# Output network: the difference of line and gelu on GpSimd, three sure bends in place of four, one signal for each spare hinge

**Profile.** The page is one execution under the profiler, slowest core; times in us unless marked ns, Lnnn a source line. Parts: engine busy times, 40 slices in busy tenths (PEclk is TensorE's granted clock), DMA queues, the critical chain, the costliest instruction groups (busy, mean ns, idle before and its releaser), DMA issues. The chain is left out here.

```text
span 6146.8 us, 107920 instructions
## 1 busy us (share of the span) xinstructions
PE 5497.9 (89%) x31674; PEld 3582.1 (58%) x31674; DVE 4964.1 (81%) x9353; ACT 3352.9 (55%) x6537; POOL 1704.9 (28%) x3544
## 2 busy tenths in 40 slices
PE   9998999999899917999999994876758999999999
PEld 6666777777788815666666663543434444444444
DVE  8995444444699978999999996986858999999998
ACT  6664444444455505666666662221217878788787
POOL 3331000000254414566656662267350000000000
PEclk9999999999999969999999996997979999999999
DMA  4441000000355521222222221256352222221221
GB/s 137 136 136 54 0 0 0 0 0 0 110 177 176 174 91 62 74 72 72 73 76 72 72 72 35 86 183 234 117 190 88 68 84 82 69 84 66 88 84 48
DMA packets 359539, 528.54 MB, mean 86 GB/s; under 512 B 28000, under 2 KB 298080, under 8 KB 359424
## 3 DMA queue, kind: packets, MB, share of 16 engines
q1 hardware_dynamic: 323120, 401.16, 20.1%
q0 software_dynamic: 36304, 126.13, 6.0%
HBM read 298.06 MB, written 229.13 MB: 86 GB/s over the span
## 5 line engine op out<-in xcount | busy, mean ns | idle before, releaser
L1766 PE MATMUL t_fetched<-t_wpart,t_onehot 128*128 128x512 f32 x4096 | 1221.8, 420 | 35.9 <-DVE t_tout L1871 16.0
L1871 DVE SCALAR_TENSOR_TENSOR t_tout<-t_fetched,t_top,t_tout 128x1024 f32<-128x1024 f32 x896 | 1149.0, 1282 | 36.3 <-PE t_fetched L1766 5.1
L1766 PEld LDWEIGHTS t_fetched<-t_wpart,t_onehot 128*128 128x128 f32 x4096 | 691.7, 188 | 269.2 <-DVE t_tout L1871 131.2
L2704 DVE SCALAR_TENSOR_TENSOR f_line<-f_hinge,f_vec,f_line 128x1024 f32<-128x1024 f32 x512 | 655.0, 1279 | 79.4 <-ACT f_hinge L2582 48.0
L2194 PE MATMUL ts_fetched<-t_wpart,ts_onehot 128*128 128x512 f32 x1608 | 506.6, 449 | 166.0 <-ACT ts_onehot L2169 60.8
L604 PE MATMUL l_ps<-l_wih,l_x 128*64 128x128 f32 (+1 forms) x6144 | 544.6, 312 | 1.0 <-DVE l_ps L530 1.0
L572 ACT ACTIVATE l_act<-l_ps 128x128 f32<-128x128 f32 x1024 | 253.6, 276 | 526.0 <-PE l_ps L604 526.0
L2194 PEld LDWEIGHTS ts_fetched<-t_wpart,ts_onehot 128*128 128x128 f32 x1608 | 304.0, 207 | 317.3 <-DVE ts_tout L2262 187.4
L604 PE MATMUL l_ps<-l_whh,l_ht 128*64 128x128 f32 (+1 forms) x6144 | 488.2, 308 | 0.0
L2621 PE MATMUL f_psc<-f_x,f_wc 128*128 128x512 f32 x1024 | 483.1, 594 | 0.0
L2634 PE MATMUL f_pso<-f_fused,f_wd 128*128 128x512 f32 x1024 | 461.9, 594 | 23.1 <-DVE f_ox L2700 23.1
(11 more groups left out here) (388 smaller groups left out, 10761.9 us busy)
## 6 DMA issues: line engine op xcount, KB each, us to landing
t<-t_tout SPq DMA_DIRECT2D x128, 512.0 KB, 2.6
f_t<-t SPq DMA_DIRECT2D x64, 1024.0 KB, 5.3
g_adj<-in_adj SPq DMA_DIRECT2D x128, 256.0 KB, 3.2
g_adjt<-in_adjt SPq DMA_DIRECT2D x128, 256.0 KB, 2.8
t_x<-x_normalised SPq DMA_DIRECT2D x130, 128.0 KB, 2.4
g_x<-in_x SPq DMA_DIRECT2D x64, 256.0 KB, 2.8
x_kept<-g_x SPq DMA_DIRECT2D x64, 256.0 KB, 2.2
g_x<-x_kept SPq DMA_DIRECT2D x64, 256.0 KB, 2.8
```

Of the source, the lines that this page charges most:

```text
L1766: mm = pe.matmul(fetched[c % RING][:, h * CH:(h + 1) * CH], one_hot[g][:, c % GRP * P:(c % GRP + 1) * P], w_part[part][:, k, h * CH:(h + 1 ...
L1871: dve.scalar_tensor_tensor(t_out[j][:, :], column[:, :], value, t_out[j][:, :], ALU.add, ALU.max)\
L2704: dve.scalar_tensor_tensor(acc[:, :], source, column(u, "bend", k), acc[:, :], ALU.mult, ALU.add)\
```

**Starting point.**

| what | value |
|---|---|
| median of three runs | 6147.24 us |
| profiled execution, and its span | 6148.58 us, 6146.8 us |
| busy over the whole span | PE 5497.9 us (89%), DVE 4964.1 us (81%), ACT 3352.9 us (55%), POOL 1704.9 us (28%) |
| POOL busy in the last ten of the 40 slices | 0 tenths |
| chain that ended last, in the output network's lines | PE f_pso 5%, f_psc 5%, f_psg 5%; DVE f_line 2%; PE f_pst 1%; ACT f_spare 1% |
| spare bends in the stage | 224, so 14 in each block of eight rounds |
| mean granted TensorE clock | 0.958 |

**Reference program.**

```python
def _L1_ffn_ref(x, Wt, bt, sl_cvx, of_cvx, sl_ccv, of_ccv, alpha, Wc, bc, Wg, bg, Wd, bd):
    s = sigmoid(alpha)                                             # one per feature, 1024 features
    t = max(x[:, None, :] + Wt[None, :, :], axis=-1) + bt          # the tropical product
    cvx = max(t * sl_cvx + of_cvx)                                 # 8 lines per feature
    ccv = min(t * sl_ccv + of_ccv)                                 # 8 lines per feature
    trop = s * cvx + (1 - s) * ccv
    classical = gelu(x @ Wc + bc)
    g = sigmoid(x @ Wg + bg)
    fused = g * trop + (1 - g) * classical
    return fused @ Wd + bd                                         # 1024 features to 256
...
x = x + _L1_ffn_ref(_layernorm(x), ...)
```

**Modification.** VectorE's subtraction of gelu from the line goes to a new GpSimd program, which waits for the whole of gelu and for the end of the round's bends. VectorE's other two operations of the previous round come after its second bend and after its third. The number of sure hinges falls from four to three, and the former last sure hinge, which was made after the spares and released both VectorE and the transposes, is gone. Each spare hinge now signals by itself: VectorE waits for one spare at a time, and TensorE's transposes wait for the count of all spares so far. The number of spares of a tile is the hinges of its richest feature less SURE, one at least, by this line of the earlier stage, which is not edited but reads SURE:

```diff
--- before.py
+++ after.py
@@ -1092,7 +1092,7 @@
 
 
 HINGES = 2 * (PIECES - 1)
-SURE = 4
+SURE = 3
 AT_WC, AT_WG, AT_WD, AT_VEC = D, 2 * D, 3 * D, 4 * D
 AT_KNOT = AT_VEC + 2
 AT_BEND = AT_KNOT + HINGES
@@ -2438,7 +2438,7 @@
         x_in, t_in = sems("x_in0", "x_in1"), sems("t_in0", "t_in1")
         x3_in, stored = sems("x3_in", "stored")
         t_turned, c_done, g_done, cls_ready, th_ready = sems("t_turned", "c_done", "g_done", "cls_ready", "th_ready")
-        sure_ready, rest_ready, chain, chained = sems("sure_ready", "rest_ready", "chain", "chained")
+        sure_ready, spare_ready, chain, chained = sems("sure_ready", "spare_ready", "chain", "chained")
         diff_ready, gated_ready, fused_ready = sems("diff_ready", "gated_ready", "fused_ready")
         fused_used, ox_ready = sems("fused_used", "ox_ready")
         CONSTS = 6
@@ -2578,7 +2578,7 @@
 
                     wait_past(act, chained, q - 1)
                     begun = not (isinstance(q, int) and q == 0)
-                    for k in range(SURE - 1):
+                    for k in range(SURE):
                         act.activation(hinge[v][:, k, :], ps_t[:, :], ACT.Relu, bias=column(u, "knot", k))\
                            .then_inc(sure_ready, 1)
                         if begun and k == 0:
@@ -2589,9 +2589,7 @@
                     wait_past(act, chained, q)
                     with act.Fori(0, more[u]) as k:
                         act.activation(spare[:, ds(k, 1), :].rearrange("p o t -> p (o t)"), ps_t[:, :], ACT.Relu,
-                                       bias=column(u, "knot", k + SURE))
-                    act.activation(hinge[v][:, SURE - 1, :], ps_t[:, :], ACT.Relu, bias=column(u, "knot", SURE - 1))\
-                       .then_inc(rest_ready, 1)
+                                       bias=column(u, "knot", k + SURE)).then_inc(spare_ready, 1)
 
                     wait_past(act, fused_ready, q - 1)
                     gate(u, q, 0)
@@ -2603,12 +2601,13 @@
         def _(pe):
             pe.wait_ge(const_in, 16 * CONSTS)
 
-            def turn(w, u, q, i_pairs):
+            def turn(w, u, i_pairs, spares):
 
                 if u % 2 == 0:
                     pe.wait_ge(t_in[w % 2], 16 * i_pairs)
 
-                wait_past(pe, rest_ready, q)
+                if spares is not None:
+                    pe.wait_ge(spare_ready, spares)
                 for g in range(CB // P):
                     mm = pe.transpose(ps_t[:, g * P:(g + 1) * P], t[w % 2][:, g, (u % 2) * P:(u % 2 + 1) * P], ident[:, :])
                 mm.then_inc(t_turned, 1)
@@ -2641,11 +2640,12 @@
                     if u == 0:
                         pe.wait_ge(x_in[j], 16 * i + 16)
                     products(j, u, q, 0)
+                    spares = before[FT] * m + before[u + 1]
                     if u < FT - 1:
                         w = (u + 1) // 2
-                        turn(w, u + 1, q + 1, 2 * m + w // 2 + 1)
+                        turn(w, u + 1, 2 * m + w // 2 + 1, spares)
                     elif not is_last(m):
-                        turn(0, 0, q + 1, 2 * m + 3)
+                        turn(0, 0, 2 * m + 3, spares)
                     products(j, u, q, 1)
                     if u > 0:
                         output_part(m, u - 1)
@@ -2661,8 +2661,9 @@
                             mm = pe.transpose(banks[2 * k + h][:, u * P:(u + 1) * P],
                                               turned_in(v)[:, 4 * h + u, k * P:(k + 1) * P], ident[:, :])
                         mm.then_inc(w_turned, 1)
+            _, before = counts(pe)
             pe.wait_ge(w_ready, 8)
-            turn(0, 0, 0, 1)
+            turn(0, 0, 1, None)
             rounds(pe, body)
             output_part(BLOCKS - 1, FT - 1)
 
@@ -2672,24 +2673,21 @@
             evict(dve, 1)
             more, before = counts(dve)
 
-            def fuse(u, q, part):
+            def opened(u, q):
 
                 v, acc = u % 2, line[u % 4]
-                if part == 0:
-                    dve.wait_ge(cls_ready, 2 * q + 2)
-                    dve.wait_ge(chained, q + 1)
-                    dve.tensor_tensor(acc[:, :], acc[:, :], cls[v][:, :], ALU.subtract).then_inc(diff_ready, 1)
-                elif part == 1:
-                    dve.wait_ge(diff_ready, q + 1)
-                    dve.wait_ge(th_ready, 2 * q + 2)
-                    dve.scalar_tensor_tensor(acc[:, :], th[v][:, :], 1.0, acc[:, :], ALU.add, ALU.mult)\
-                       .then_inc(gated_ready, 1)
-                else:
-                    dve.wait_ge(gated_ready, q + 1)
-
-                    wait_past(dve, fused_used, q - 1)
-                    dve.scalar_tensor_tensor(fused[v][:, :], acc[:, :], 0.5, cls[v][:, :], ALU.mult, ALU.add)\
-                       .then_inc(fused_ready, 1)
+                dve.wait_ge(diff_ready, q + 1)
+                dve.wait_ge(th_ready, 2 * q + 2)
+                dve.scalar_tensor_tensor(acc[:, :], th[v][:, :], 1.0, acc[:, :], ALU.add, ALU.mult).then_inc(gated_ready, 1)
+
+            def fuse(u, q):
+
+                v, acc = u % 2, line[u % 4]
+                dve.wait_ge(gated_ready, q + 1)
+                dve.wait_ge(cls_ready, 2 * q + 2)
+                wait_past(dve, fused_used, q - 1)
+                dve.scalar_tensor_tensor(fused[v][:, :], acc[:, :], 0.5, cls[v][:, :], ALU.mult, ALU.add)\
+                   .then_inc(fused_ready, 1)
 
             def total(m):
 
@@ -2710,28 +2708,41 @@
                     v, q = u % 2, m * FT + u
                     done = SURE * q + before[FT] * m + before[u]
                     acc = line[u % 4]
-                    for k in range(SURE - 1):
-                        dve.wait_ge(sure_ready, (SURE - 1) * q + k + 1)
+                    begun = not (first and u == 0)
+                    for k in range(SURE):
+                        dve.wait_ge(sure_ready, SURE * q + k + 1)
                         if k > 0:
                             dve.wait_ge(chain, done + k)
                         bend(u, acc, hinge[v][:, k, :], k)
-                        if not (first and u == 0):
-                            fuse((u - 1) % FT, q - 1, k)
+                        if begun and k == 1:
+                            opened((u - 1) % FT, q - 1)
+                    if begun:
+                        fuse((u - 1) % FT, q - 1)
                     if u == 1 and not first:
                         total(m - 1)
-                    dve.wait_ge(rest_ready, q + 1)
-                    dve.wait_ge(chain, done + SURE - 1)
-                    bend(u, acc, hinge[v][:, SURE - 1, :], SURE - 1)
                     with dve.Fori(0, more[u]) as k:
+                        dve.wait_ge(spare_ready, before[FT] * m + before[u] + k + 1)
                         dve.wait_ge(chain, done + k + SURE)
                         bend(u, acc, spare[:, ds(k, 1), :].rearrange("p o t -> p (o t)"), k + SURE)
                     dve.wait_ge(chain, done + SURE + more[u])
                     dve.memset(pause[:, :], 0.0).then_inc(chained, 1)
 
             rounds(dve, body)
-            for part in range(3):
-                fuse(FT - 1, BLOCKS * FT - 1, part)
+            opened(FT - 1, BLOCKS * FT - 1)
+            fuse(FT - 1, BLOCKS * FT - 1)
             total(BLOCKS - 1)
+
+        @block.gpsimd
+        def _(pool):
+            def body(i, j, m):
+                for u in range(FT):
+                    q, acc = m * FT + u, line[u % 4]
+                    pool.wait_ge(cls_ready, 2 * q + 2)
+                    pool.wait_ge(chained, q + 1)
+                    pool.tensor_tensor(acc[:, :], acc[:, :], cls[u % 2][:, :], ALU.subtract).then_inc(diff_ready, 1)
+
+            rounds(pool, body)
+
 
 
 def full_kernel(nc, a, out):
```

**Outcome.** Run time went up by 0.68%.

The changed kernel takes 6189.81 us (median of four runs, 6186.04 to 6190.81) against 6147.01 us before: the ratio is 1.0068, with a 95% interval of 1.0051 to 1.0086. It is slower by 42.8 us. The profiled execution spans 6188.7 us, before 6146.8 us. All of it lies in the output network: from the first to the last of the 128 short pauses with which VectorE ends a round, 4640.0 to 6131.0 us passed before (1491.0 us) and 4639.7 to 6172.7 us after (1533.0 us), so the stage starts at the same moment and is 42.0 us longer.

A forecast was written before the change was run, and what follows sets the result against it. VectorE (11.9 us a round) and TensorE (11.17) run almost level; saving 1.22 us puts VectorE at about 10.7, below TensorE. Of 67 us of returnable TensorE idle time, 58 us was the likely gain: 6089 us, range 6060 to 6122.

The forecast's parts named there:

- The step that failed: Output network, each round: VectorE covers GpSimd's difference of about 2.35 us with two bends, 2.56 us, so it barely waits.
- GpSimd's own time: GpSimd's difference in the output network: about 2.35 us, between 742 ns for 256 columns and 4499 ns for 2048.
- The way to the slower side: Output network: GpSimd takes some 4 us, VectorE waits 1.5 us in each of 128 rounds; about 6185 us; slower: 0.08.
- That tiles with few bends lose one: Output network: tiles with four bends or fewer now lose one bend on both VectorE and ScalarE.
- TensorE's period of 11.17 us: Output network: TensorE alone needs 11.17 us from one round's products to the next where nothing holds it back.
- The gain of 58 us: Output network: likely gain from TensorE's idle time, of which 67 us, at most 93 us, can come back.
- somewhat: Output network: tiles with many bends still hold TensorE up, the spare buffer being single and ScalarE working nearly as long.

**Why the prediction was wrong.**

**The main cause.** Each of VectorE's bends, which add a hinge times its bend to the line, reads two large operands from SBUF, and it stands still while GpSimd's subtraction reads SBUF. The sure bends went from 1279 to 1963 ns in the mean, 384 x 0.684 us = 263 us or 2.05 us in each of the 128 rounds, to save 1.22 us of subtraction a round. With the subtraction put back on VectorE and the rest of the change kept, the kernel took 6127.24 us; with only the subtraction moved to GpSimd, 6220.66 us, where the kernel before took 6149.27 us beside them and the whole change 6189.81 us.

**The step that failed** was that VectorE covers GpSimd's subtraction with two bends of 2.56 us together and barely waits. It did barely wait: once, for 2.7 us. But the two bends took 4.79 us beside the subtraction in place of 2.56. The step took the length of a bend from rows in which GpSimd was idle, and gave the two engines as independent. That it was reading, and not the buffers or the signal, is shown by two runs in which the subtraction was left out: with GpSimd subtracting buffers of its own the time was 6190.01 us, and with GpSimd only filling buffers 6117.85 us, with bends of 1283 ns.

The Trainium skill states this rule on the page "SBUF — State Buffer", in the section "Who interferes with whom": a VectorE instruction with two inputs in SBUF contends with a GpSimd instruction that reads SBUF, and not with one that only writes it. The traces agree: 4.77 us for two bends beside a reading operation, 1.29 us for one beside a fill. The same page says in the section "SBUF: two separate sides" that whichever of the two starts first has the pair of ports that the two engines share for its whole length and fully blocks the other. The traces agree where the starts lie apart: a subtraction that started 0.21 to 0.70 us into a bend left this bend at 1.28 us, took 2.79 to 3.29 us itself and stretched the next bend; where its record starts at most 0.04 us behind the bend's, GpSimd went first, and the bend took up to 3.47 us. The other half of the rule is that a VectorE instruction with at most one SBUF input, outside what the page calls the 2-port perf modes, does not contend with GpSimd. It agrees with an earlier stage, the tropical product, where 896 operations of the bends' kind and shape with one operand in PSUM never took over 1286 ns while GpSimd worked beside many of them; no run changed where VectorE's operands lie.

**GpSimd's own time** was right where nothing held it up: 2.35 us was worked out between two other sizes, and the median was 2357 ns. The mean was 2615 ns, since in 42 of the 128 rounds a bend held up the subtraction, to at most 3.29 us.

**The way to the slower side** was that GpSimd takes some 4 us beside a busy VectorE, which then waits for it 1.5 us in each round, and 6185 us for the kernel. That lies close to the 6189.81 us measured, but by luck. GpSimd slowed down in a third of the rounds only and not to 4 us, and VectorE waited for it once; what VectorE lost, 2.05 us a round, it lost inside its bends.

**That tiles with few bends lose one** was right: 736 bends in the stage became 704.

**TensorE's period of 11.17 us** from one round's products to the next, where nothing holds it back, stood after the change too: its products started at 5567.24 and 5578.41 us.

**The gain of 58 us was too high in any case.** It took back most of the time that TensorE had stood idle: from 4700 us on 40.4 us before the transposes, and 23.1 us before the output products, waiting for the total, which is VectorE's closing sum of a block. In the run in which GpSimd only filled buffers, where the bends are undisturbed, the second fell to 0.3 us but the first, from 4640 us on, only from 42.2 to 30.7 us, and the kernel gained 31 us. (VectorE still waited 27.6 us for GpSimd's signal in that run, so it is near the change without the stop, but not the same.) ScalarE still has to make the last spare hinge of a tile with many hinges before the transposes can start: with the subtraction back on VectorE, TensorE waited there up to 3.3 us at a time. The prediction said that such tiles would hold it up "somewhat", and put a price of about 9 us on what was 31.

**What to carry to other kernels.**

Before moving an elementwise operation to an idle GpSimd, look at what VectorE does at that moment: if its operations read two tensors from SBUF, time GpSimd's operation as if it ran on VectorE too, at GpSimd's length (here 2.36 us in place of 1.22). The stop showed in no list of waits here; it showed as a longer mean of the same instruction on the same shape, so compare the means of every group on the neighbouring engine before and after. A fill on GpSimd cost the bends nothing here, and a VectorE operation with one operand in PSUM ran beside GpSimd without loss. One tensor in SBUF may not be safe by itself: in an earlier stage of the kernel before, VectorE's normalisation of 128x256 values (g_xn, one tensor from SBUF) took 527 to 547 ns in the 128 cases in which it ran beside GpSimd's 128x128 additions, and 402 to 414 ns in the other 128. No run takes the cause of that apart.

**What the runs showed of the hardware beyond that.**

**The stop works in the other direction as well.** A bend also holds up GpSimd. With the subtraction on GpSimd and all else as before, its median was 3277 ns, against 2357 ns in the changed kernel: in 78 of 128 rounds it started 0.05 us or more behind a bend and was held up. In the run in which GpSimd only filled buffers, its addition of a single element took 0.63 us where it began in the middle of a bend: the bend ran from 5611.15 to 5612.43 us, the addition from 5611.85 to 5612.48 us. Additions of that size took 183 ns in the stages of the kernel before. The fills behind it, which read nothing, were not held up: all 256 took 0.94 to 0.95 us.

**TensorE's clock fell after a wait.** In the changed kernel TensorE stood idle for 2.56 us before the output products of a block, waiting for the total (VectorE's closing sum of the block before), and its eight matmuls there took 5.40 us where others took 3.60. The stretches of the kernel after (busy us of each engine, then the granted clock, the DMA share and GB/s) show why:

```profile
5618.00:5621.00 3.00, 0.73 (x2) 0.00 (x0) 3.00 (x3) 2.70 (x4) 0.00 (x0) 1.00 0.00 0
...
5622.00:5623.00 1.00, 1.00 (x2) 0.39 (x2) 0.81 (x2) 0.00 (x0) 0.00 (x0) 0.50 0.72 291
5623.00:5624.00 1.00, 1.00 (x2) 0.33 (x1) 0.91 (x1) 0.00 (x0) 0.00 (x0) 0.50 1.01 373
...
5626.00:5627.00 1.00, 1.00 (x4) 0.42 (x3) 1.00 (x1) 1.00 (x2) 1.00 (x1) 1.00 0.99 344
```

After the idle stretch the granted clock was 0.50, the lower level of 1.2 GHz, for some 3 us, and then full again. Over the whole stage the output products went from 594 to 612 ns in the mean, 1024 x 18 ns = 18 us more on TensorE. That this cost the kernel time is not shown: between 5618 and 5640 us the chain that ended last runs through VectorE's total and bends and has no piece of TensorE. Nor does the clock fall only with the stop: with the subtraction back on VectorE it was 0.50 from 5003 to 5009 us, after TensorE had waited 3.10 us before the transposes. The output products kept 593 ns there, and the wait for the total was 4.3 us in all.
